# A Mamba-2 block with a spline-weight FFN on one core: a body of its own for the last stage, with its epilogue by chunk, and a mask added on TensorE in half of its slots

## The diff under test

Every other body is as before. The last one becomes `last_body()` on each engine:

- In every second slot (k odd) of it, a second bf16 matmul (identity x `upper`) adds 1e30 above the diagonal to the differences in PSUM, and ScalarE does only `Exp(-x)`, straight from PSUM; the other 16 slots keep `Relu` and `Exp`.
- `lm` has six slots instead of four there, the differences go round three PSUM banks instead of two, the product with the tokens lags three slots instead of two, and its accumulator alternates between two banks by chunk.
- `D*x`, the gate, the squares and the output projection of chunk q-1 are done during the slots of chunk q, by chunk instead of by block of channels; only those of chunk 3 come behind the loop. The sum of squares takes four accumulating matmuls per chunk, in place of GpSimd's adding the four blocks first.
- The state after the last chunk of each batch (q = 2, 3), which nobody reads, is not made.
- The scaling by the root mean square and the store go by batch; the root mean square is computed for chunks 0 to 2 together and for chunk 3 alone.
- The constants `upper` and `ident_h` are made once by GpSimd, at the end of its part of the first body.

```diff
@@ -163,6 +164,31 @@
 def head(g, j):
     return 8 * (g // 2) + 2 * j + g % 2
+def block_of(q):
+    return cols(q).start // P
+def is_last(r):
+    return r == NST - 1
+FAR = 1e30
+def masked(r, k):
+    return is_last(r) and k % 2 == 1
+def read_count(r, k):
+    return 32 * r + sum(not masked(r, i) for i in range(k + 1))
+def lm_slots(r):
+    return 6 if is_last(r) else 4
 def row_group(g):
...
@@ -321,7 +347,9 @@
             pcoef_t = sb("pcoef_t", [P, 3, P], c=early)
             wv = [sb(f"wv{i}", [P, RPP, SEG], c=early) for i in range(3)]
         segl = sb("segl", [P, 4, 2, ST], BF16)
-        lm = sb("lm", [P, XB, 4 * P])
+        upper = sb("upper", [P, 4 * P], BF16)
+        ident_h = sb("ident_h", [P, P], BF16)
+        lm = sb("lm", [P, lm_slots(NST - 1), 4 * P])
         y = sb("y", [P, XB, ST])
         tt = sb("tt", [P, 2, NQ, HEADS])
         gm = sb("gm", [P, NQ, P])
...
@@ -397,9 +425,23 @@
         block = ctx.enter_context(nc.Block())
-        def times_cb(eng, k):
-            slot = lm[:, k % 4, :].rearrange("p (h l) -> p h l", h=4)
+        po_last = [psum[0][:].rearrange("p (t h) -> p t h", t=2), psum[1][:].rearrange("p (t h) -> p t h", t=2)]
+        def seg_bank(r, k):
+            return (pseg[0], pseg[1], psum[3])[k % 3] if is_last(r) else pseg[k % 2]
+        def ss_bank(q):
+            return psum[3] if q == NQ - 1 else pm
+        def py_of(r, q):
+            return psum[2] if is_last(r) and q % 2 else py
+        def times_cb(eng, r, k):
+            slot = lm[:, k % lm_slots(r), :].rearrange("p (h l) -> p h l", h=4)
             return eng.tensor_tensor(slot, slot, gm[:, k // G, :].unsqueeze(1).broadcast_to([P, 4, P]), ALU.mult)
         @block.sync
...
@@ -469,6 +511,12 @@
                     sp.dma_start(out_st[b, r], res[:, b * HB:(b + 1) * HB, :]).then_inc(sm["st_out"], 16)
                 sp.wait_ge(sm["st_out"], 32 * (r + 1))
+            def store_last():
+                for b in range(BATCH):
+                    sp.wait_ge(sm["fin_done"], b + 1)
+                    sp.dma_start(out_st[b, NST - 1], res[:, b * HB:(b + 1) * HB, :]).then_inc(sm["st_out"], 16)
+                sp.wait_ge(sm["st_out"], 32 * NST)
             def load_res(s):
                 for b in range(BATCH):
                     sp.dma_start(res[:, b * HB:(b + 1) * HB, :], x_st[b, s]).then_inc(sm["ld_res"], 16)
...
@@ -633,11 +682,20 @@
                 if k == 1:
                     pe.wait_ge(sm["xpad_ready"], NQ * r + 1)
-                if k >= 2:
-                    pe.wait_ge(sm["seg_read"], 32 * r + k - 1)
+                if k == 2 and is_last(r):
+                    pe.wait_ge(sm["pj_dve"], N_DVE * NST)
+                    pe.wait_ge(sm["pj_act"], N_ACT * NST)
+                if k >= ahead and masked(r, k - ahead):
+                    pe.wait_ge(sm["l_ready"], 32 * r + k - ahead + 1)
+                elif k >= ahead:
+                    pe.wait_ge(sm["seg_read"], read_count(r, k - ahead))
                 n, f = row_group(g)
                 last = nc.tensor.matmul(bank[:, :], segl[:, n, f, q * P:(q + 1) * P], segr[:, q, f, :],
-                                        start=True, stop=True)
+                                        start=True, stop=not masked(r, k))
+                if masked(r, k):
+                    pe.wait_ge(sm["far_ready"], 2)
+                    last = nc.tensor.matmul(bank[:, :], ident_h[:], upper[:], start=False, stop=True)
                 last.then_inc(sm["seg_psum"], 1)
             def yd(r, k):
...
@@ -649,14 +707,16 @@
                     pe.wait_ge(sm["m_dve"], m_by_dve(NQ * G - 1) * r + m_by_dve(k))
                 if g == 0:
                     pe.wait_ge(sm["xpad_ready"], NQ * r + q + 1)
-                    if q:
+                    if is_last(r) and q:
+                        pe.wait_ge(sm["y_sum"], NQ * r + q - 1)
+                    elif q:
                         pe.wait_ge(sm["y_sum"], NQ * r + q)
                     else:
                         pe.wait_ge(sm["po_free"], r + 1)
                 for j in range(4):
-                    last = nc.tensor.matmul(py[32 * j:32 * j + 32, (g // 2) * P:(g // 2 + 1) * P],
-                                            xpad[:, q % 2, head(g, j), :], lm[:, k % 4, j * P:(j + 1) * P],
+                    last = nc.tensor.matmul(py_of(r, q)[32 * j:32 * j + 32, (g // 2) * P:(g // 2 + 1) * P],
+                                            xpad[:, q % 2, head(g, j), :], lm[:, k % lm_slots(r), j * P:(j + 1) * P],
                                             start=(g % 2 == 0), stop=(g % 2 == 1), skip_group_check=True)
                 last.then_inc(sm["m_used"], 1)
...
@@ -771,6 +831,84 @@
                     pe.wait_ge(sm["u_ready"], CB * s + CB)
                     x_tok(0, pseg[1])
+            def y_off(r, q):
+                for j in range(XB):
+                    last = nc.tensor.matmul(pm[:, j * P:(j + 1) * P], state[q % BATCH][:, j * P:(j + 1) * P],
+                                            u[:, XB + 1, cols(q)], start=True, stop=True)
+                last.then_inc(sm["o_psum"], 1)
+            def state_in(r, q):
+                nc.tensor.matmul(pm[:, :], b_tok[:, q, :], xdec[:, q % 2, :], start=True,
+                                 stop=True).then_inc(sm["s_psum"], 1)
+            def out_last(r, q, j):
+                n = block_of(q)
+                nc.tensor.matmul(po_last[n // 2][:, n % 2, :], y[:, j, cols(q)], wo[:, j, :],
+                                 start=(j == 0 and q < 2), stop=(j == XB - 1),
+                                 skip_group_check=True).then_inc(sm["o_used"], 1)
+            def square_sum(r, q):
+                pe.wait_ge(sm["sq_ready"], XB * r + q + 1)
+                n = block_of(q)
+                for j in range(XB):
+                    last = nc.tensor.matmul(ss_bank(q)[:, n:n + 1], square(q)[:, j * P:(j + 1) * P], ones[:, 0:1],
+                                            start=(j == 0), stop=(j == XB - 1))
+                last.then_inc(sm["ss_psum"], 1)
+            def last_body():
+                r = NST - 1
+                seg(r, 0)
+                for k in range(NQ * G):
+                    q, g = divmod(k, G)
+                    if k + 1 < NQ * G:
+                        seg(r, k + 1)
+                    if k >= LAST_LAG:
+                        yd(r, k - LAST_LAG)
+                    if g == 3:
+                        pe.wait_ge(sm["xpad_ready"], NQ * r + q + 1)
+                        if not q:
+                            pe.wait_ge(sm["po_free"], r + 1)
+                        if q >= 2:
+                            pe.wait_ge(sm["s_ready"], NQ * r + q - 1)
+                        y_off(r, q)
+                    if g == 5 and q < BATCH:
+                        pe.wait_ge(sm["y_off"], NQ * r + q + 1)
+                        pe.wait_ge(sm["xdec_ready"], NQ * r + q + 1)
+                        state_in(r, q)
+                    if g == 6 and q:
+                        if q == 1:
+                            pe.wait_ge(sm["evac_done"], NST)
+                            pe.wait_ge(sm["out_w"], XB)
+                        pe.wait_ge(sm["y_gated"], XB * r + q)
+                        for j in range(XB):
+                            out_last(r, q - 1, j)
+                    if g == 7 and q < NQ - 1:
+                        if q < BATCH:
+                            pe.wait_ge(sm["s_ready"], NQ * r + q + 1)
+                        else:
+                            pe.wait_ge(sm["y_off"], NQ * r + q + 1)
+                        x_tok(q + 1, pm)
+                for k in range(NQ * G - LAST_LAG, NQ * G):
+                    yd(r, k)
+                pe.wait_ge(sm["y_off"], NQ * r + NQ)
+                for q in range(NQ - 1):
+                    square_sum(r, q)
+                pe.wait_ge(sm["y_gated"], XB * r + NQ)
+                out_last(r, NQ - 1, 0)
+                out_last(r, NQ - 1, 1)
+                square_sum(r, NQ - 1)
+                out_last(r, NQ - 1, 2)
+                out_last(r, NQ - 1, 3)
             def body(s, A, B):
                 r = s - 1
                 for k in range(SLOTS[B]):
...
@@ -961,21 +1094,46 @@
                     nc.scalar.activation(etot[:].rearrange("p a b -> p (a b)"), pseg[1][:, 0:NQ * HEADS],
                                          ACT.Copy).then_inc(sm["et_ready"], 1)
+            def last_body():
+                r = NST - 1
+                for k in range(NQ * G):
+                    q, g = divmod(k, G)
+                    decay(r, k)
+                    if g == 5 and q:
+                        square_last(r, q - 1)
+                square_last(r, NQ - 1)
+                for q, n in ((NQ - 2, slice(0, NQ - 1)), (NQ - 1, slice(NQ - 1, NQ))):
+                    act.wait_ge(sm["ss_psum"], r + q + 1)
+                    nc.scalar.activation(ss_sb[:, n], ss_bank(q)[:, n], ACT.Copy).then_inc(sm["ss_ready"], 1)
+            def square_last(r, q):
```

(154 more changed lines are left out.)

8 lines of the change are left out of this document (2 added, 6 removed).

## What the kernel has to compute

```python
xn = layernorm(x)
x  = x + mamba(xn) + ffn(xn)          # ffn: silu(xn Wg) * (xn Wu), then Wd; weights rebuilt from a spline

# mamba, 32 heads of 16, state 128:
gate, hBC, dt = split(xn @ in_proj_w.T)
xs, B, C = split(silu(causal_conv1d(hBC)))
Ad = A * softplus(dt + dt_bias)
A_cum = cumsum(Ad)                     # within a chunk
L = exp(A_cum[l] - A_cum[s]) for l >= s, else 0
M = (C B^T) * L
y = M @ (xs * dt) + (C @ state) * exp(A_cum) + D * xs
y = y * silu(gate)
y = y * rsqrt(mean(y * y) + eps) * norm_w
return y @ out_proj_w.T
```

## Where the time went without the edit

| | before |
|---|---|
| median of 3 runs | 846.98 us (846.6 to 849.0) |
| the profiled execution: its own time / its span | 849.57 us / 847.2 us |
| PE (TensorE) busy | 787.1 us, 93% of the span |
| DVE (VectorE) busy | 618.1 us, 73% |
| ACT (ScalarE) busy | 537.5 us, 63% |
| POOL (GpSimd) busy | 285.1 us, 34% |
| chain of waits, by engine | PE 70%, ACT 12%, DVE 10%, issue 6% |

### Its profile

The page is one execution under the profiler, slowest core; times in us unless marked ns, Lnnn a source line. Parts: engine busy times, 40 slices in busy tenths (PEclk is TensorE's granted clock), DMA queues, the critical chain, the costliest instruction groups (busy, mean ns, idle before and its releaser), DMA issues.

```text
span 847.2 us, 14590 instructions
## 1 busy us (share of the span) xinstructions
PE 787.1 (93%) x5369; PEld 543.4 (64%) x5369; DVE 618.1 (73%) x976; ACT 537.5 (63%) x1045; POOL 285.1 (34%) x326
## 2 busy tenths in 40 slices
PE   3869989999999999999999999999999999999875
PEld 1557855678566865678566866668666866667334
DVE  8463467876877778877878867877778867767565
ACT  4654288755866478755867468754867468754781
POOL 3113134402632144503633134503543134403342
PEclk9988999999999999999999999999999999999798
DMA  5622200040103020040103020040203110040100
GB/s 159 247 78 36 33 26 2 9 59 28 49 9 53 9 76 1 9 60 27 50 9 50 11 75 2 9 58 17 62 9 44 17 51 1 10 58 9 44 1 25
DMA packets 33526, 33.42 MB, mean 39 GB/s; under 512 B 11312, under 2 KB 28464, under 8 KB 33072
## 3 DMA queue, kind: packets, MB, share of 16 engines
q1 hardware_dynamic: 33456, 32.50, 16.7%
HBM read 23.81 MB, written 8.68 MB: 38 GB/s over the span
## 4 chain that ended last, share of the span: by engine, by line
PE 70%; ACT 12%; DVE 10%; issue 6%; POOL 2%; DMA 0%; DVEq 0%; SPq 0%; ACTq 0%; POOLq 0%
PE ps L598 29%; PE ps L620 18%; PE ps L658 6%; PE ps L639 5%; ACT lm L976 4%; DVE lm L403 3%; PE ps L802 3%; PE ps L794 3%; ACT lm L978 2%; DVE acc L1154 2%; ACT acc L926 1%; PE ps L666 1%; PE ps L558 1%; DVE inter L1182 1%; ACT L992 1%
## 5 line engine op out<-in xcount | busy, mean ns | idle before, releaser
L403 DVE TENSOR_TENSOR lm<-lm,gm 128x512 f32<-128x512 f32 x200 | 159.2, 799 | 83.8 <-ACT lm L978 83.8
L976 ACT ACTIVATE lm<-ps 128x512 f32<-128x512 f32 x256 | 151.1, 590 | 99.8 <-PE ps L639 99.6
L978 ACT ACTIVATE lm<-lm 128x512 f32<-128x512 f32 x256 | 161.6, 631 | 8.0
L1154 DVE SCALAR_TENSOR_TENSOR acc<-pre,cw,acc 128x512 f32<-128x512 f32 x144 | 120.2, 836 | 11.0 <-ACT halo L929 10.7
L620 PE MATMUL ps<-wdn,inter 128*128 128x256 f32 x512 | 123.4, 385 | 3.7 <-ACT wdn L859 3.7
L658 PE MATMUL ps<-lm,xpad 128*32 128x128 f32 x2048 | 109.0, 288 | 15.4 <-DVE lm L403 9.0
L403 POOL TENSOR_TENSOR lm<-lm,gm 128x512 f32<-128x512 f32 x56 | 73.4, 1310 | 146.5 <-ACT lm L978 146.5
L598 PE MATMUL ps<-xnt_h,wgu_h 128*128 128x512 f32 x256 | 112.8, 441 | 4.1 <-DVE wgu_l L1125 4.0
L878 ACT ACTIVATE th<-ps 128x512 f32<-128x512 f32 x96 | 56.8, 591 | 91.7 <-PE ps L598 89.0
L620 PEld LDWEIGHTS ps<-wdn,inter 128*128 128x128 f32 x512 | 96.8, 192 | 17.7 <-ACT wdn L859 3.9
L658 PEld LDWEIGHTS ps<-lm,xpad 128*32 128x32 f32 x2048 | 41.1, 108 | 100.5 <-issue 67.7
(11 more groups left out here) (177 smaller groups left out, 1244.5 us busy)
## 6 DMA issues: line engine op xcount, KB each, us to landing
e_sb<-e_rows SPq DMA_DIRECT2D x64, 128.0 KB, 5.3
xin<-in_hidden_states SPq DMA_DIRECT2D x16, 256.0 KB, 3.8
res<-in_hidden_states SPq DMA_DIRECT2D x16, 256.0 KB, 3.0
out<-res SPq DMA_DIRECT2D x16, 256.0 KB, 2.5
spline_w<-wv SPq DMA_DIRECT2D x3, 1032.0 KB, 6.3
segl<-a_parts SPq DMA_DIRECT2D x96, 8.0 KB
segr<-a_parts SPq DMA_DIRECT2D x96, 8.0 KB
raw_in<-in_in_proj_w SPq DMA_DIRECT2D x1, 1376.0 KB, 6.4
```

The costliest lines, as they stand in the source:

```text
L403: return eng.tensor_tensor(slot, slot, gm[:, k // G, :].unsqueeze(1).broadcast_to([P, 4, P]), ALU.mult)
L976: nc.scalar.activation(slot, pseg[k % 2][:], ACT.Relu).then_inc(sm["seg_read"], 1)
L978: nc.scalar.activation(slot, slot, ACT.Exp, scale=-1.0).then_inc(sm["l_ready"], 1)
L1154: ins = V.scalar_tensor_tensor(a, pre[:, j % 2, :, k:k + ST_B], cw[:, j, k:k + 1], a, ALU.mult, ALU.add)
```

## Forecast, written ahead of the run

The prediction took TensorE to limit the last body's loop, at 43 to 44 us. From 847 us it took 9.5 us for the tail and 5 us for the loop, giving 832.5 us, between 827 and 839 us.

## On the chip

The kernel now needs 1.6% less time.

The kernel after takes 833.68 us (median of 4 runs, 830.63 to 834.74) against 846.79 us for the kernel before on the same chip: a ratio of 0.9843, with a 95% interval of 0.9817 to 0.987, so 13.1 us or 1.6% faster. The forecast was 832.5 us, between 827 and 839 us.

What follows compares the result with a forecast made beforehand.

Steps and rivals of the forecast that it cites:

- The tail: Behind the last body's loop: only chunk 3 is left, about 9 us in place of 18.5, 9.5 us gained.
- the steps behind the last square: In the tail: squares, their folding, root, scaling and store, 10.15 us before; less fold and half of scaling and sums after.
- the 1.3 us of GpSimd's folding: In the tail: GpSimd's fold of the squares, 1.3 us, goes from the 10.15 us behind the last square.
- The loop's length: Last body's 32 slots: 48.3 us before, 43 to 44 us after, limited by TensorE; 5 us gained.
- TensorE's added work: In the loop: twelve output products (6 us) and sixteen masks (7 us) come, two state products (2 us) go; busy times overlap.
- Its price for a mask: On TensorE in the loop: at most 0.43 us for each of sixteen masks, 7 us together.
- The 2 us for the two state products: On TensorE in the last body: two state products are no longer made, which takes 2 us of work away.
- The clock: TensorE's granted clock in the loop, 0.72 to 0.92 before, expected nearer to 1 with fewer gaps.
- its way to a slower kernel: TensorE's 47 us of loop work mostly at 1.2 GHz: loop some 60 us, time about 849 us; chance of slower 0.02.
- ScalarE: In the loop: 38.9 us of work becomes 31 us, sixteen relus fewer and three squares more, so it no longer sets the pace.

## Afterwards

### Why the prediction was right

**The main cause** of the 13.1 us (846.8 to 833.7 us) is the epilogue worked by chunk during the slots. What stands behind the loop shrank from 18.6 to 9.5 us in the traces: before, `D*x` and the gates of all four chunks took 7.6 us of VectorE there, and all output products stood there; after, only one chunk's gate, squares and output products do. The loop took in that work and became no longer for it (48.4 to 43.0 us). With all of the change but the mask the kernel took 839.2 us, 7.3 us less than the kernel before, measured beside it at 846.6 us. With only the twelve output products of chunks 0 to 2 put back behind the loop it took 840.1 us. The mask gives a further 5.5 us (839.2 to 833.7 us; the runs of the two, 835.3 to 841.0 and 830.6 to 834.7 us, do not overlap). It gives that only in the new body: put alone into the kernel before, it moved the time by nothing measurable (845.2 us, ratio 0.9996, 0.9969 to 1.0024). What the six buffers, the third bank, the second accumulator bank, the longer lag and the two state products left out are worth was not tried apart from the moved epilogue.

**The tail.** The prediction summed what it took to be left: a sum, a gate and the steps behind the last square, all for chunk 3 alone, 9 us. It measured 9.5 us. The size was right, the path was not. The kernel also leaves the sums of squares of chunks 0 to 2 behind the loop, 2.77 us of TensorE, for which the prediction had no term, and the chain of waits runs over TensorE for the first 5.95 us. The squares of chunk 3 were there at 823.80 us, their sum started at 825.40 us. These 1.6 us took the place of the 1.3 us of GpSimd's folding that the prediction had struck out. They were made up for by steps that turned out shorter: the power in the root took 0.57 us for one column in place of 1.02 us for four, and the scaling and the store 3.5 us in place of 5.0 us. That the total came within 0.5 us is in part luck.

**The loop's length.** It was put at 43 to 44 us, and is 43.0 us (48.4 before). With TensorE as its new limit the step was right for the second half, where TensorE is busy 18.99 of 19.7 us at full granted clock, and where eight more masks added 1.5 us. It was wrong as a picture of the whole: the first half is as long as before (23.3 against 23.6 us), although gates, `D*x` and output products moved in (VectorE is busy 18.73 us there in place of 14.29). Without the mask the new body's first half takes 26.7 us, at a granted clock of 0.81 in place of 0.93. TensorE still waits 3.4 us there for VectorE's scaled product with the state. Neither leaving out `D*x` (3.3 us) nor moving GpSimd's products to VectorE (3.7 us) changed that; masks in all 32 slots, which relieve ScalarE further, brought it to 2.3 us.

**TensorE's added work.** The prediction summed the busy times of the rows (7 us for the masks, 6 us for the output products) and then said that they overlap. Its price for a mask, at most 0.43 us, was a recorded length. The masks cost 0.19 us each where TensorE is full: about 3 us for sixteen. The records of matmuls that follow one another overlap (0.38 us long, 0.22 us from start to start); the distance between starts is the price. The output products cost about 5.5 us and were half hidden: taken out of the loop they shortened it by 2.8 us. The 2 us for the two state products agree with the trace, 1.12 us each; the group of rows that the prediction names for them does not hold them.

**The clock.** The prediction hoped for a higher granted clock with fewer gaps, and gave the opposite as its way to a slower kernel. The clock rose: in the loop's halves from 0.78 and 0.93 to 0.93 and 1.00. TensorE's busy time in the loop stayed nearly the same (37.4 us before, 38.0 after) although some 8.5 us of full-clock work (masks 3 us, output products 5.5 us) came in and 2 us went; an instruction at the lower level is busy for longer.

**ScalarE.** The prediction held that 16 relus fewer leave it 31 us of work and take it off the path. It had 29.2 us, and in the second half it is off the path. The prediction said nothing of what else kept TensorE waiting. With the mask alone in the kernel before, ScalarE's busy time in the loop fell from 36.9 to 27.8 us and the loop only from 48.4 to 46.5 us, while TensorE's wait for the sum of y, which frees the single accumulator bank, grew from 3.5 to 6.4 us. That wait is absent in the kernel after, where a second bank lets TensorE go on; how much of this is due to the bank, the six buffers or the longer lag was not tried apart.

**What stays unsettled** is the tail's spread: in three kernels in which it has the same work (no mask, masks everywhere, GpSimd's products moved) it took 11.2 to 11.7 us, and 9.5 us in the kernel after and in the one without `D*x`. The difference lies in the granted clock; in two of the three TensorE was as busy at the end of the loop as in the kernel after, so nothing that was changed is seen to cause it. Of the 6.4 us by which the mask shortens loop and tail in the profiled executions, 2.2 us are of this kind, and a part of the 4.2 us in the loop is the clock's too, since its first half ran at 0.93 with the mask and at 0.81 without.

### What to carry to other kernels

When the last stage of a pipelined kernel has nothing to overlap with, give it a body of its own and do its epilogue per chunk inside it; what it can save is read from the chain behind the last main product. Then ask which engine carries the new tail, and what earlier chunks still leave to it: here three chunks' sums of squares kept the last chunk's waiting for 1.6 us, and whether they would be cheaper inside the loop was not tried. Taking work off one engine pays only if the next wait in line goes too: read all waits of the consumer in that stretch, since here the wait for one accumulator bank grew by 2.9 us when ScalarE had 9.1 us less to do. And price an added matmul by the distance between starts in a full stretch, not by its recorded length.

### What the runs showed of the hardware

The granted clock in the tail fell to 0.50 at different places of the same work. In the kernel after it held 1.00 to about 826.6 us, 4.9 us into the tail, past the last square sums; without the mask it fell 2.6 us into it, with TensorE busy all the while from the tail's start, though only 0.43 and 0.41 us in the two windows of 1 us before it. Such gaps are not needed for it: with masks in all slots and with GpSimd's products on VectorE it fell 3.1 and 2.8 us into the tail, and there TensorE was busy all through these two windows, as in the kernel after. Windows of 1 us of the kernel after and then of the one without the mask, each at the same distance from the last product with the tokens:

```profile
823.70:824.70 1.00, 1.00 (x9) 0.97 (x9) 0.00 (x0) 0.27 (x2) 0.00 (x0) 1.00 0.00 0
824.70:825.70 1.00, 1.00 (x9) 0.92 (x8) 0.00 (x0) 0.00 (x0) 0.91 (x2) 1.00 0.00 0
```

```profile
823.80:824.80 1.00, 1.00 (x9) 1.00 (x9) 0.00 (x0) 0.42 (x2) 0.00 (x0) 0.81 0.00 0
824.80:825.80 1.00, 1.00 (x3) 0.82 (x3) 0.00 (x0) 0.02 (x1) 0.82 (x2) 0.50 0.00 0
```

At the lower level, 1.2 GHz, TensorE stays "busy" throughout and takes about twice as long for the same work: chunk 3's first two output products last 2.05 us without the mask and 1.11 us in the kernel after, its sum of squares 1.71 and 0.95 us. The tail is 2.2 us longer for it.

The same happens ahead, where all kernels have the same instructions but for the mask's two constants, which the kernel before does not make: the start of the last body lies anywhere from 774.6 to 780.7 us in the eight traces. In the window from 60 to 80 us, in the first body, the granted clock is 0.83 in the kernel before and in the kernel after and 1.00 in the ones without and with all masks, and those two start their last body some 4 us ahead of the kernel after. So spans of single executions can't be compared to better than several us here; stretches that begin at the same instruction can.
